# A transformer layer on eight cores: one program per engine in place of four barriered stages

## The diff under test

The four blocks become one, in which each engine's program runs its parts one after the other; buffers and semaphores keep the stages apart. The tiles are placed in SBUF in another order, so that those loaded early for a stage lie where the stage ahead has no live buffer. SyncE issues the loads of the first two attention groups ahead of the stores of the last "qkv" unit, the activations of the first "post" tile during groups 10 to 13, and the first eleven weight tiles during groups 14 to 24. GpSimd loads `at_bf` and `bt_bf` at the start of attention. On VectorE the copy of a finished head now stands ahead of the mask of the same step. The diff is shown without the changes of indentation, cut to its core.

```diff
-    with nc.Block("setup") as block:          # "qkv", "attn", "post" likewise
...
-            e.wait_ge(s_const, 16 * NCONST)   # end of sp_setup
...
+    w_slab = [sb("w_bf0", [128, DC, 512], BF16, ga)]
     x_half = [sb(f"x_bf{i}", [128, DC, 1024], BF16, ga) for i in range(2)]
-    w_slab = [sb(f"w_bf{i}", [128, DC, 512], BF16, ga) for i in range(2)]
+    w_slab.append(sb("w_bf1", [128, DC, 512], BF16, ga))
...
         def sp_qkv(e):
...
+                if j == NJ - 4:
+                    e.wait_ge(s_job, NJ - 4)
+                    for i in range(4):
+                        e.wait_ge(s_st[i], 16 * (NJ // 4 - 2))
+                    load_group(e, 0)
+                    load_group(e, 1)
                 wait_evac(e, j)
...
-            for i in range(4):
-                e.wait_ge(s_st[i], 16 * (NJ // 4))
...
+    def load_weight_tile(e, w):
+        g, rest = divmod(w, 2 * NOC * 8)
+        ph, rest = divmod(rest, NOC * 8)
+        oc, f4 = divmod(rest, 8)
+        e.dma_start(out=wt[w % NWR][:], in_=(wo_b, wff_b)[ph][oc, :, f4 * 4:f4 * 4 + 4, :]).then_inc(s_w[w % NWR], 16)
+
     def pool_attn(e):
+        for i in range(4):
+            e.wait_ge(s_st[i], 16 * (NJ // 4))
+        e.dma_start(out=at_bf[:], in_=at.rearrange("(c p) n -> p c n", p=128)).then_inc(s_ab[0], 16)
+        e.dma_start(out=bt_bf[:], in_=bt[:]).then_inc(s_ab[1], 16)
         rest = range(NCQ, len(casts))
...
     def sp_attn(e):
...
-        load_group(0)
-        load_group(1)
+        for i in range(4):
+            e.wait_ge(s_st[i], 16 * (NJ // 4))
         for g in range(NG):
+            if 10 <= g < 14:
+                if g == 10:
+                    for i in range(2):
+                        e.wait_ge(s_ast[i], 16 * (KVH // 2))
+                e.dma_start(out=act[0][:, g - 10, :, :].rearrange("p f t -> p (f t)"),
+                            in_=a_dram[0, g - 10]).then_inc(s_a0[g - 10], 16)
+            if 14 <= g < 14 + NWR:
+                if g == 14:
+                    for j in range(NCS):
+                        e.wait_ge(s_cast[j], 16 * (len(casts) // 2 // NCS))
+                load_weight_tile(e, g - 14)
...
     def pe_attn(e):
+        e.wait_ge(s_const, 16 * NCONST)
...
                 if n >= 3:
                     e.wait_ge(s_exp, n - 2)
+                else:
+                    wait_evac(e, NJ - 4 + n)
...
     def dve_attn(e):
...
         for n in range(NPAIR + LAG):
+            m = n - LAG
+            head_ends = m >= 0 and pairs[m][3] == 4 * pairs[m][0] + 3
+            if head_ends:
+                qt, kv, r, p = pairs[m]
+                e.wait_ge(s_av, m + 1)
+                e.tensor_copy(out=avs[(qt * KVH + kv) % 3][:, r, :], in_=ps_av[:]).then_inc(s_avc, 1)
             if n < NPAIR:                      # the mask of pair n, as before
...
-            e.wait_ge(s_av, m + 1)
-            e.tensor_copy(out=avs[g % 3][:, r, :], in_=ps_av[:]).then_inc(s_avc, 1)
...
     def pool_post(e):
+        e.wait_ge(s_av, NPAIR)
+        e.wait_ge(s_den, NDEN)
+        e.wait_ge(s_mul, 4 * (NG - 2))
         for g in range(NQT):                   # load_x and store_y, as before
...
     def sp_post(e):
-        for ts in range(4):
-            e.dma_start(out=act[0][:, ts, :, :].rearrange("p f t -> p (f t)"),
-                        in_=a_dram[0, ts]).then_inc(s_a0[ts], 16)
+        for w in range(NWR, NW):
...
     def column_pass(g, ph, oc):                # in pe_post
...
                             if i >= 8:
                                 e.wait_ge(s_ev, i - 7)
+                            elif i == 6:
+                                e.wait_ge(s_avc, 4 * NG)
+                            elif i == 7:
+                                e.wait_ge(s_denc, NG)
...
     def act_post(e):
+        e.wait_ge(s_mul, 4 * NG)
         load_bias(0)
...
+    with nc.Block("layer") as block:
+        def sp_layer(e):                       # the other engines likewise
+            sp_setup(e)
+            sp_qkv(e)
+            sp_attn(e)
+            sp_post(e)
```

More of the change, by code:

```diff
@@ L185, in wait_evac @@
             e.wait_ge(s_eva, j + 1 - job_kind[:j + 1].count("v"))
[L187 to L198, removed]
-                else:
[L200 to L232, removed]
@@ new lines, in pool_qkv @@
+    def pool_qkv(e):
+        for i, (kind, seq, dc2) in enumerate(load_order):
+            if i >= NLS:
+                e.wait_ge(s_ldp[i % NLS], 16 * (i // NLS))
+            rows = slice(dc2 * 256, dc2 * 256 + 256)
+            if kind == "x":
+                if seq >= 2 and dc2 == 0:
+                    e.wait_ge(s_job, 4 * x_last[seq - 2] + 4)
+                e.dma_start(out=x_half[seq % 2][:, 2 * dc2:2 * dc2 + 2, :],
+                            in_=xt_p[rows, x_tok[seq]:x_tok[seq] + 1024].rearrange(
+                                "(c p) t -> p c t", p=128)).then_inc(s_ldp[i % NLS], 16)
+            else:
+                wk_, idx = w_order[seq]
+                if seq >= 2 and dc2 == 0:
+                    e.wait_ge(s_job, 4 * w_last[seq - 2] + 4)
+                e.dma_start(out=w_slab[seq % 2][:, 2 * dc2:2 * dc2 + 2, :],
+                            in_=wten[wk_][rows, idx * 512:idx * 512 + 512].rearrange(
+                                "(c p) n -> p c n", p=128)).then_inc(s_ldp[i % NLS], 16)
+                if seq >= 4:
+                    cast_piece(e, (seq - 4) * 16 + dc2)
@@ new lines, in pe_qkv, with need, product @@
+    def pe_qkv(e):
+        seen = set()
+        def need(kind, seq, dc):
+            if (kind, seq, dc // 2) not in seen:
+                seen.add((kind, seq, dc // 2))
+                wait_piece(e, kind, seq, dc // 2)
+        for u, (w, x, dc_major) in enumerate(units):
+            wt, xt_ = w_slab[w % 2], x_half[x % 2]
+            is_v = w_order[w][0] == "v"
+            def product(k, sub, dc):
+                j = 4 * u + k
+                if is_v:
+                    tb = 2 * k + sub
+                    lhsT, rhs = xt_[:, dc, tb * 128:(tb + 1) * 128], wt[:, dc, :]
+                else:
+                    lhsT, rhs = wt[:, dc, k * 128:(k + 1) * 128], xt_[:, dc, sub * 512:(sub + 1) * 512]
+                mm = e.matmul(pa[j % 4][:, sub, :], lhsT, rhs, start=(dc == 0), stop=(dc == DC - 1))
+                if sub == 1 and dc == DC - 1:
+                    mm.then_inc(s_job, 1)
+            if dc_major:
+                for dc in range(DC):
+                    need("x", x, dc)
+                    need("w", w, dc)
+                    for k in range(4):
+                        if dc == 0 and u > 0:
+                            wait_evac(e, 4 * u + k - 4)
+                        for sub in range(2):
+                            product(k, sub, dc)
+            else:
+                for k in range(4):
+                    wait_evac(e, 4 * u + k - 4)
@@ L235, in pe_qkv @@
                         need("w", w, dc)
[L236 to L268, removed]
-                e.wait_ge(s_st[j % 4], 16 * (j // 4))
[L270 to L276, removed]
@@ L296, in build_program, with act_qkv @@
[L296 to L300, removed]
+                        for sub in range(2):
+                            product(k, sub, dc)
+    def act_qkv(e):
+        for j in range(NJ):
+            kind, idx = w_order[units[j // 4][0]]
+            if kind == "v":
+                continue
+            chunk = idx * 4 + j % 4
+            e.wait_ge(s_job, j + 1)
+            if j >= 4:
+                e.wait_ge(s_st[j % 4], 16 * (j // 4))
+            e.activation(out=estage[j % 4][:], in_=pa[j % 4][:].rearrange("p s t -> p (s t)"),
+                         func=AF.Identity, bias=bias_sb[kind][:, chunk:chunk + 1]).then_inc(s_eva, 1)
@@ new lines, in dve_qkv @@
+    def dve_qkv(e):
+        e.wait_ge(s_bv, 16)
+        for j in range(NJ):
+            kind, idx = w_order[units[j // 4][0]]
+            if kind != "v":
+                continue
+            e.wait_ge(s_job, j + 1)
+            e.wait_ge(s_st[j % 4], 16 * (j // 4))
+            for sub in range(2):
+                ev = e.tensor_tensor(
+                    out=estage[j % 4][:].rearrange("p (k c d) -> p c k d", k=4, c=2)[:, sub],
+                    in0=pa[j % 4][:, sub, :].rearrange("p (k d) -> p k d", k=4),
+                    in1=bv_bc[:, idx * 512:(idx + 1) * 512].rearrange("p (k d) -> p k d", k=4),
+                    op=ALU.add)
+            ev.then_inc(s_evd, 1)
@@ new lines, in sp_qkv @@
+    def sp_qkv(e):
+        e.dma_start(out=bv_bc[:], in_=bv.rearrange("(o d) -> o d", o=1).to_broadcast([128, DKV])).then_inc(
+            s_bv, 16)
+        for j in range(NJ):
+            w, x, _ = units[j // 4]
+            kind, idx = w_order[w]
+            t0 = x_tok[x]
+            if j == NJ - 4:
[4 more added lines that the diff above has]
+                load_group(e, 1)
+            wait_evac(e, j)
+            if kind == "v":
+                c0 = t0 // 128 + 2 * (j % 4)
```

(176 more changed lines are left out.)

800 lines of the change are left out of this document (320 added, 480 removed).

## The program it belongs to

```python
def attn(x, Wq, bq, Wk, bk, Wv, bv, Wo, bo):        # x: (4, 4096, 4096) f32, 32 heads, 8 KV heads, head dim 128
    q = (x @ Wq + bq) ...; k = (x @ Wk + bk) ...; v = (x @ Wv + bv) ...
    k, v = repeat(k, 4), repeat(v, 4)
    scores = einsum('bhqd,bhkd->bhqk', q, k) / sqrt(128) + causal_mask
    return (softmax(scores) @ v) ... @ Wo + bo

def ffn(x, lora_A, lora_B, W, bias, lora_weights):  # 8 adapters of rank 16, scale 2
    h = einsum('bsd,nrd->nbsr', x, lora_A)
    return einsum('bsd,od->bso', x, W) + bias + einsum('nbsr,nor->bso', h, lora_B * coef)

x = layernorm(x + attn(x, ...))
x = layernorm(x + ffn(x, ...))
```

## Where the time went without the edit

| | |
|---|---|
| time, median of 3 runs | 4998.26 us (4986.19 to 5052.25) |
| profiled execution, its own time | 4985.98 us |
| its span on the slowest core (spans of all cores 4969.8 to 4984.0) | 4984.0 us |
| TensorE busy | 4794.8 us (96%) |
| ScalarE busy | 1363.0 us (27%) |
| VectorE busy | 974.0 us (20%) |
| GpSimd busy | 512.5 us (10%) |
| mean granted TensorE clock | 0.99 of full |
| DMA traffic | 680.86 MB, mean 137 GB/s |

### Profiler output for the unedited kernel

How to read it: one execution, slowest core, us unless ns; L and a number is a source line. 1 busy time by engine, 2 the same in 40 slices (tenths; PEclk the granted TensorE clock), 3 DMA queues, 4 the chain that set the end, 5 groups by cost and what they waited for, 6 DMA issues and landing times. The chain is left out here.

```text
span 4984.0 us, 67692 instructions; the slowest of 8 cores (4969.8 to 4984.0 us)
## 1 busy us (share of the span) xinstructions
PE 4794.8 (96%) x24864; PEld 2154.6 (43%) x24864; DVE 974.0 (20%) x1953; ACT 1363.0 (27%) x1641; POOL 512.5 (10%) x790
## 2 busy tenths in 40 slices
PE   6999999999999986999999996999999999999998
PEld 2444444444444433444444442444444444444443
DVE  0000000000000005432221111232323232333323
ACT  0000000000000015899999994011102000200111
POOL 2110022221111100000000000100020011002000
PEclk9999999999999999999999998999999999999999
DMA  9745577777656615554443334855685578458554
GB/s 143 115 66 87 87 93 103 99 103 100 89 88 86 89 34 157 150 141 113 98 114 91 91 91 117 252 167 175 192 267 173 155 235 255 144 146 271 186 149 155
DMA packets 369164, 680.86 MB, mean 137 GB/s; under 512 B 58192, under 2 KB 234320, under 8 KB 360016
## 3 DMA queue, kind: packets, MB, share of 16 engines
q0 software_dynamic: 172448, 241.22, 29.8%
q1 hardware_dynamic: 187184, 418.53, 27.1%
q10 hardware_dynamic: 9216, 16.78, 1.3%
HBM read 752.71 MB, written 152.31 MB: 182 GB/s over the span
## 5 line engine op out<-in xcount | busy, mean ns | idle before, releaser
L672 PE MATMUL psd<-wt,act 128*128 128x512 bf16 x8192 | 1780.4, 379 | 48.5 <-DMA wt<-wo_b 47.2
L228 PE MATMUL pa<-x_bf,w_bf 128*128 128x512 bf16 x6144 | 1337.9, 380 | 58.4 <-DMA w_bf<-wk 54.3
L672 PEld LDWEIGHTS psd<-wt,act 128*128 128x128 bf16 x8192 | 801.3, 98 | 1012.9 <-issue 51.6
L465 ACT ACTIVATE pt_sb<-ps_s 128x1024 bf16<-128x1024 f32 (+3 forms) x1280 | 1044.1, 911 | 162.7 <-PE ps_s L420 162.3
L228 PEld LDWEIGHTS pa<-x_bf,w_bf 128*128 128x128 bf16 x6144 | 600.8, 98 | 794.8 <-issue 80.0
L436 PE MATMUL ps_av<-pt_sb,v_sb 128*128 128x512 bf16 (+3 forms) x2560 | 681.0, 348 | 48.6 <-DVE avs L503 48.2
L420 PE MATMUL ps_s<-q_sb,k_sb 128*128 128x512 bf16 (+3 forms) x2560 | 685.3, 350 | 12.3 <-DMA v_sb<-v_scr 10.9
L493 DVE TENSOR_TENSOR pt_sb<-pt_sb,mask_sb 128x256 bf16<-128x256 bf16 x512 | 149.3, 292 | 1849.7 <-ACT pt_sb L465 1849.4
L228 PE MATMUL pa<-w_bf,x_bf 128*128 128x512 bf16 x2048 | 442.2, 379 | 0.0
L848 DVE TENSOR_TENSOR r_sb<-psd,r_sb 128x512 f32<-128x512 f32 x256 | 175.7, 686 | 1086.6 <-PE psd L689 612.2
L436 PEld LDWEIGHTS ps_av<-pt_sb,v_sb 128*128 128x128 bf16 x2560 | 238.1, 98 | 305.5 <-issue 97.7
(11 more groups left out here) (48 smaller groups left out, 1011.7 us busy)
## 6 DMA issues: line engine op xcount, KB each, us to landing
wt<-wo_b SPq DMA_DIRECT2D x256, 512.0 KB, 7.8
wt<-wff_b SPq DMA_DIRECT2D x256, 512.0 KB, 4.2
x_bf<-xt_p POOLq DMA_DIRECT2D x64, 512.0 KB, 18.5
wo_b<-wo POOLq DMA_DIRECT2D x128, 256.0 KB, 17.0
w_bf<-wq POOLq DMA_DIRECT2D x128, 256.0 KB, 17.5
wff_b<-wff POOLq DMA_DIRECT2D x128, 256.0 KB, 5.3
rbc<-rec_scr SPq DMA_DIRECT2D x32, 1024.0 KB, 5.2
r_sb<-x_q POOLq DMA_DIRECT2D x128, 256.0 KB, 8.0
```

The source lines that it names most:

```text
L228: mm = e.matmul(pa[j % 4][:, sub, :], lhsT, rhs, start=(dc == 0), stop=(dc == DC - 1))
L465: e.activation(out=pt_sb[n % NPT][:, :, s:512], in_=ps_s[n % 3][:, :, s:512], func=AF.Exp, scale=ISQ).then_inc(s_exp, 1)
L672: mm = e.matmul(psd[4 * (oc % 2) + ts][:], act[g % 2][:, ts, f, :], wt[w % NWR][:, f % 4, :], start=(f == 0), stop=stop)
```

## On the chip

New time over old: 0.9862, so faster.

The kernel after takes 4920.64 us (median of 5 runs), against 4998.26 us before. Measured side by side the ratio is 0.9862, 95% interval 0.9845 to 0.9880: 1.4% faster, not the 2.2% of the forecast, and 0.6 us above the top of its range. The 4998.26 us is the median of three executions from 4986.19 to 5052.25 us; the profiled executions took 4985.98 us before and 4918.55 us after, 67 us apart.

A forecast was written before the change was run, and what follows sets the result against it. TensorE, busy for 96% of the span at almost full clock, was taken as the bound, so only idle time could go: 13 + 12 + 35 + 50 = 110 us, 4998 - 110 = 4888 us, range 4862 to 4920 us.

The forecast's parts named there:

- four savings of TensorE's idle time: Start 13 us, projections to attention 12 us, inside attention 35 us, attention to output stage 50 us; sum 110 us.
- The gap before the output stage: Attention to output stage: 47.2 us wait for first weight tile, then half-clock matmuls; early loads to save 50 us.
- The worry that the x rows would land late: Output stage: x rows land late beside the weight refills and hold the evictions for 10 to 20 us; a milder miss.
- The gap before attention: Projections to attention: 10.9 us wait for first keys, queries, values, then half-clock matmuls; loads one unit earlier save 12 us.
- The start: Set-up delays the first x load to 14.64 us; load stream and TensorE move forward by about 13 us.
- The copy of a finished head ahead of the mask: First query tile of attention: 31 waits, 48.2 us, for VectorE's copy; putting it first saves 35 us of 48.
- The step that failed in size is the first: Inside attention: the copy stands behind a later pair's mask and so ScalarE's exponential; it now comes first; waits total 48.2 us.
- The second step: Inside attention: ScalarE and VectorE have little slack, so some returns as exponential or mask waits; 35 us of 48 saved.
- The strongest way to the other side: TensorE without pauses granted 3% less clock over 4795 busy us: adds 144 us, giving 5032 us; held unlikely.

## Afterwards

### Why the forecast had the direction right and the size wrong

The forecast was 4888 us, from four savings of TensorE's idle time that add to 110 us; measured were 4920.6 us, and 71 us in the stages. So 39 us of savings are missing, but the time is only 33 us off: the 4998.26 us from which the forecast subtracts lie 12 us above the execution (4985.98 us) whose stages are compared here, which is luck. The main cause of the gain is that the first loads of attention and of the output stage now go out while the stage ahead still computes: TensorE's wait for the first keys, queries and values (11.1 us on the median core) and for the first weight tile (43.9 us) went to nearly nothing, 55 of the 71 us. With only the early loads of the output stage taken back, and still no barrier, every core waited 47.0 to 52.2 us again. The single program was what let those loads go early; a missing barrier alone closes nothing there. For the smaller wait ahead of attention no run took the early loads back.

**The gap before the output stage, 50 us expected.** Right. The median core gained 46.6 us: its gap of 43.9 us and 2.7 us in the output stage, where the first matmuls ran at 0.22 us each in place of 0.45 (3.57 us for eight). The worry that the x rows would land late did not come true: TensorE's output matmuls no longer waited for an eviction (1.3 us before on core 7), and once, 38 us into the stage, for a weight tile (3.4 us on core 7).

**The gap before attention, 12 us expected.** Right: 10.9 us. The forecast added about 1 us for matmuls at a lower clock behind the gap. That clock did rise (on core 7 it was 0.79 in the first 20 us of attention in the kernel before, and 1.00 from the start of attention to 1860 us in the kernel after), but the first pause inside attention lowered it to 0.72 and 0.77 in the next two stretches of 10 us.

**The start, 13 us expected.** Half right. The first matmul did come 13 us earlier (26.1 to 13.0 us on the median core), but the first unit ended only 7.9 us earlier (ScalarE's first eviction at 106.5, then 98.6 us), and the projections 7.8 us. The failed step is that the whole load stream would move forward unchanged. The set-up stage had kept its small transfers out of the way of the first unit's loads; now they run beside them, while the first unit is bound by loads. SyncE needed 22.91 us to issue the one for the low-rank weights, where it was 5.77 us before (core 7). With all but one of the small transfers held back until the first unit's loads had landed, and the 512 KB of the value bias with them, the first unit ended at 91.1 us and the projections at 1820.4 us. That is 7.5 and 8.8 us earlier than in the kernel after. In four kernels that start as the kernel after does, the first unit ended at 96.3 to 97.1 us and the projections at 1824.5 to 1827.0 us. So the cause is shown, and it is worth 4 to 9 us; up to 5 us of the shortfall can be the scatter of one execution.

**The copy of a finished head ahead of the mask, 35 us expected of 48.** Wrong, and this is 30 of the missing 39 us: attention gained 5.4 us. The forecast let nothing of the 48 us stay and 13 us return under another name; on core 7, 28.5 us stayed and 13.6 us returned.

The step that failed in size is the first. The copy was taken to be free of ScalarE once it stood ahead of one mask. VectorE runs its program in order, and the mask of the step before still stands ahead of the copy and waits for its own exponential. On core 7 a head was finished at 1913.34 us and its copy began at 1914.32, behind such a mask. The wait fell from 1.6 to 0.95 us for each of some 30 heads, not to nothing. With the copy one step earlier still, these waits fell from 28.5 to 9.5 us in all.

The second step had its size right by luck and its cause wrong. The forecast said that what came back would be owed to the little slack of ScalarE and VectorE. What came back is a wait for a mask (0.3 to 13.9 us on core 7) behind which stands a trip through DRAM: the row sums of a group are stored, read back across partitions, and VectorE takes their reciprocal two heads later, in order ahead of the next masks. Before, the trip fitted into two heads: VectorE waited 1.0 us for it in the whole first query tile of core 7, and 17.7 us after. Now the heads are shorter, and in the first group the trip is longer, since the change also put the loads of the low-rank matrices (two of 1 MB, beside stores of 8 KB) at the start of attention: 12.9 us from the first store to the read on core 7. With these loads moved to the second query tile it took 5.6 us, and 19.5 us where the loads had gone. In that kernel attention took 1214.7 us on the median core, against 1204.0 in the kernel after. With the loads in the last tile they fell between two trips; the longest mask wait of core 7 was 2.3 us, and attention took 1198.4 us. The stores wait with a load of SyncE's own: it issues k, q and v of a later group right ahead of them, and the read behind the stores went out within 1 us of the landing of v on all eight cores. This load of v took 14.2 us to land beside GpSimd's two loads and 6.1 us without them. The Trainium skill says in "DMA: Bandwidth & Descriptors", section "Issuing engines are not separate DMA queues", that transfers started by different engines run on the same DMA engines and interleave; the trace agrees, as the load of v is SyncE's and the two that slow it are GpSimd's.

The faster the heads, the more the trip binds. With the copy earlier alone, attention took 1206.8 us, as the mask waits rose to 28.6 us and behind one pause of 12.93 us (core 3) the clock stood at 0.50 for a stretch of 10 us. With the earlier copy, the loads in the last tile and the reciprocal one head later, it took 1191.6 us, and VectorE now waited at the second half of the trip, for the broadcast reciprocals (16.5 us in 6 waits in the first query tile of core 3, none in the kernel after). So some 12 of the 30 us missing here are shown to be recoverable; that the rest would follow from a shorter trip is argued, not shown.

The strongest way to the other side, less clock for a TensorE without pauses, did not happen: the granted clock rose from 0.990 to 0.994.

### What to carry to other kernels

Price the gap between two stages as the tail of one plus the first loads of the other, and send these loads early; a barrier that is gone brings only what was allowed to move with it. Before you count an in-order engine's instruction as free, list everything that stands ahead of it in the steps before, not only in its own. Small transfers on a short loop (here the stores of row sums, 8 KB each) set the pace once the compute around them is made faster, so put large loads where the loop has slack, look at what the same queue holds ahead of the small ones, and hold back set-up transfers that nobody needs yet while the first stage is bound by loads.

### What the runs showed of the hardware that was not expected

Four stores of 8 KB, with 5.6 us from the first of them to the read that follows, took 12.9 and 19.5 us when two loads of 1 MB had been issued from another engine some 9 to 16 us ahead of them. Those two had landed 5 and 10 us before the stores came through; the load of v that stood ahead of the stores in their own queue landed with them. The Trainium skill says in "DMA: Bandwidth & Descriptors", section "Queues, rings and completion order", that a transfer's semaphore increment lands only after every earlier write of the same DMA engine, across its queues. That would make a small store wait for the writes of a larger load ahead of it; the trace agrees with the direction (the load of v landed at about 1865.2 us, the read behind the stores went out at 1864.93), and doesn't tell this from plain sharing of the engines.

The issue of one transfer of 0.5 KB from SyncE took 4.3 to 5.8 us on the eight cores with only two small transfers issued ahead of it, 22.1 to 23.5 us beside the first loads, and 19.5 to 23.1 us when it was held back behind them, beside the next ones.
